# Entry of the global attention started inside the feed-forward stage, half by half

### Which function is being tuned?

```python
def _L0_attn_ref(X, W_qkv, b_qkv, W_out, b_out):
    ...
    qkv = X @ W_qkv + b_qkv
    qkv = qkv.reshape(b, l, H, 3, D)
    Q, K, V = (qkv[..., 0, :], qkv[..., 1, :], qkv[..., 2, :])
    scores = jnp.einsum('bqhd,bkhd->bhqk', Q, K) / scale + alibi
    weights = jax.nn.softmax(scores, axis=-1)
    attn = jnp.einsum('bhqk,bkhd->bqhd', weights, V)
    attn = attn.reshape(b, l, H * D)
    return attn @ W_out + b_out
...
x = x + 0.5 * _L0_ffn_ref(_layernorm(x, axis=-1), ...)
x = x + _L0_attn_ref(_layernorm(x, axis=-1), ...)
x = x + 0.5 * _L0_ffn_ref(_layernorm(x, axis=-1), ...)
```

### What was edited?

The last feed-forward layer ahead of the attention takes in calls of the attention's entry. TensorE does the norm of half 0 after the variance of half 1, its projections after `up(4)`, and its values and row steps 0 and 1 after `down(1)`; ScalarE and VectorE take their parts at matching places of their queues. Row steps of the first pair alternate between banks 2 and 3 and banks 4 and 5 (later 0 and 1), with one step written ahead. The norm of half 1 and row steps 2 and 3 come next, then chunk 0, the projections of half 1, and chunks 1 to 3 between row steps 4 to 11; from chunk 4 on, the next pair's four projections and its row steps (`FIRST_AT`) go between the chunks. The buffers `acc`, `ot` and `aprobs` are laid out ahead of `aqq`, `akk` and `aqm`, in memory that the feed-forward stage shares.

```diff
+            acc = fs("acc", [P, 2, 2, HALF])
+            ot = fs("ot", [P, T])
+            aprobs = fs("aprobs", [P, 3, 2, HALF])
             aqq, akk = ...
-            aprobs = fs("aprobs", [P, 3, 2, HALF])
-            acc = fs("acc", [P, 2, 2, HALF])
-            ot = fs("ot", [P, T])
...
+        FIRST_AT = {5: ROWS[0:1], 6: ROWS[1:3], 7: ROWS[3:5], 8: ROWS[5:7], 9: ROWS[7:9], 10: ROWS[9:10], 11: ROWS[10:11]}
+        ROW_BANK = (2, 4, 2, 4, 2, 0, 2, 0, 2, 0, 2, 0)
+        CEN_BANK, VAR_BANK = (1, 0), (2, 1)
...
# TensorE, blocks of a feed-forward layer
                 variance(1)
...
+                if entry is not None:
+                    entry[0]()
                 up(3)
...
                 up(4)
...
+                if entry is not None:
+                    entry[1]()
                 up(5)
                 if later is None:
                     down(1)
+                if entry is not None:
+                    entry[2](lay)
...
# TensorE, attention
-                def row_scores(g, q, step):
+                def row_scores(g, q, step, bank=2, depth=0):
...
-                    pe.wait_ge(amax_done, g * NR + r)
+                    pe.wait_ge(amax_done, g * NR + r - depth)
...
-                it = s * APAIRS
-                pe.wait_ge(ln_done, (s * LNS + 1 + LAYERS) * 2 + 2)
-                for b in range(2):
-                    for j in range(2):
-                        project(it, 0, j, b, j, (alo_done, it * 4 + 1 + j) if b else None)
-                for b in range(2):
-                    values(it, b, 6 + b)
-                for step in ROWS:
-                    row_scores(it, 0, step)
-                turn_maxima(it, 0, 1, (alo_done, it * 4 + 4))
-                for j in range(2):
-                    scores(it, 0, 0, j, first=True)
-                pair(it, 0, first=True)
...
+                def norm(b, free):
...
+                    mm(psum[:, CEN_BANK[b], :], centre[:, :], x[:, half(b)], start=True, stop=True).then_inc(cen_done, 1)
+
+                def norm_variance(b):
...
+                    mm(psum[:, VAR_BANK[b], :], meanw[:, :], (lsq, rstd)[b][:, b, :], start=True, stop=True).then_inc(
+                        var_done, 1)
+
+                def first_rows(steps):
+                    for r in steps:
+                        row_scores(s * APAIRS, 0, ROWS[r], ROW_BANK[r], 1 if r else 0)
+
+                def entry_norm():
+                    norm(0, None)
+                    norm_variance(0)
+
+                def entry_projections():
+                    pe.wait_ge(ln_done, (s * LNS + 1 + LAYERS) * 2 + 1)
+                    for j in range(2):
+                        project(s * APAIRS, 0, j, 0, j)
+
+                def entry_rows(lay):
+                    it = s * APAIRS
+                    values(it, 0, 0, (alo_done, it * 4 + 1))
+                    first_rows((0,))
+                    pe.wait_ge(u_done, lay * (2 * HT) + 5)
+                    first_rows((1,))
+
+                def first_pair():
...
+                    norm(1, (avcopy_done, it * 2 + 1))
+                    first_rows((2,))
+                    first_rows((3,))
+                    pe.wait_ge(alo_done, it * 4 + 2)
+                    norm_variance(1)
+                    turn_maxima(it, 0, 7, (ymlp_done[1], (s * 2 + 1) * LAYERS))
+                    for j in range(2):
+                        scores(it, 0, 0, j, first=True)
+                    pe.wait_ge(ln_done, (s * LNS + 1 + LAYERS) * 2 + 2)
+                    for j in range(2):
+                        project(it, 0, j, 1, j)
+                    for j in range(2):
+                        scores(it, 0, 1, j)
+                    weighted(it, 0, 0)
+                    values(it, 1, 0, (alo_done, it * 4 + 3))
+                    first_rows((4,))
+                    for j in range(2):
+                        scores(it, 0, 2, j)
+                    weighted(it, 0, 1)
+                    pe.wait_ge(avcopy_done, it * 2 + 2)
+                    first_rows((5, 6))
+                    for j in range(2):
+                        scores(it, 0, 3, j)
+                    weighted(it, 0, 2)
+                    first_rows((7,))
+                    weighted(it, 0, 3)
+                    first_rows((8, 9, 10, 11))
+                    turn_maxima(it, 1, 7, (arow_done, it * 4 + 2))
+                    project(g, 1, 0, 0, 0, (amax_done, it * NR + NR))
+                    for j in range(2):
+                        scores(it, 0, 4, j)
+                    for c in range(4, NCH):
...
# ScalarE, blocks of a feed-forward layer
+                if entry is not None:
+                    entry[0]()
                 gelu(3)
                 gelu(4)
...
+                if entry is not None:
+                    entry[1]()
                 gelu(5)
                 nc.scalar.preload_act_table_set(LN_EXP)
...
# ScalarE, attention
+                def entry_norm():
+                    norm(0)
+
+                def entry_keys():
+                    for j in range(2):
+                        keys(s * APAIRS, 0, j, 0, j)
...
+                def first_pair(cols):
...
+                    norm(1)
+                    maxima(it, 0, 0, 7)
+                    both(it, 0, 0, cols, True)
+                    for j in range(2):
+                        keys(it, 0, j, 1, j)
+                    for c in range(1, 4):
+                        both(it, 0, c, cols, True)
+                    maxima(it, 0, 1, 7)
+                    keys(g, 1, 0, 0, 0)
+                    both(it, 0, 4, cols)
...
# VectorE, blocks of a feed-forward layer
+                if entry is not None:
+                    entry[0](0)
                 scaled(1)
+                if entry is not None:
+                    entry[1](0)
...
                 gated(4)
+                if entry is not None:
+                    entry[2]()
                 gated(5)
                 if later is None:
                     mlp_added(1)
+                if entry is not None:
+                    entry[0](1)
+                    entry[3]()
...
# VectorE, attention
-                ts(x[:, :], x[:, :], about[:, 0:1], None, ALU.add).then_inc(abias_done, 1)
+                def norm(b):
+                    dve.wait_ge(rstd_done, (s * LNS + 1 + LAYERS) * 2 + b + 1)
+                    tt(h[:, half(b)], psum[:, CEN_BANK[b], :], rstd[:, b, :], ALU.mult).then_inc(ln_done, 1)
+                    dve.wait_ge(res_done, s * 4 + b + 1)
+                    ts(x[:, half(b)], x[:, half(b)], about[:, 0:1], None, ALU.add).then_inc(abias_done, 1)
...
+                def entry_parts():
+                    for j in range(2):
+                        parts_of(s * APAIRS, 0, j, 0, j)
+
+                def entry_rows():
+                    biased_values(s * APAIRS, 0, 0, 0)
+                    dve.wait_ge(u_done, (s * (2 * LAYERS) + LAYERS) * (2 * HT))
+                    first_rows((0, 1))
+
+                def first_pair():
...
+                    first_rows((2, 3))
+                    norm(1)
+                    for j in range(2):
+                        parts_of(it, 0, j, 1, j)
+                    biased_values(it, 0, 1, 0)
+                    first_rows(range(4, NR))
+                    parts_of(g, 1, 0, 0, 0)
...
+                return (lambda b: residual(s, 0, b)), norm, entry_parts, entry_rows, rest
```

More of the change, by code:

```diff
@@ L496, in layer, with blocks @@
                 return queries_keys, values, turned, scores, turned_probs, weighted, centred, variance, up, down
-            def blocks(this, lay, below, later):
+            def blocks(this, lay, below, later, entry):
                 (queries_keys, values, turned, scores, turned_probs, weighted, centred, variance, up, down) = this
@@ L652, in output, with pair @@
                     mm(psum[:, bank, :], awo[:, :], ot[:, half(b)], start=True, stop=True).then_inc(awo_done, 1)
-                def pair(it, q, first=False, last=False):
+                def pair(it, q, last=False):
                     def service(c):
@@ L659, in service @@
                             project(g, 1 - q, 0, 0, 1, (arow_done, it * 4 + 2))
-                        if c == 1 and not first:
+                        if c == 1:
                             summed(it - 1, 1, 0, (avcopy_done, it * 2 + 2))
@@ L664, in service @@
                             if not last:
-                                project(g, 1 - q, 1, 0, 0, (alo_done, g * 4 - 1) if first else (arc_done, it * 2))
-                        if c == 3 and not first:
+                                project(g, 1 - q, 1, 0, 0, (arc_done, it * 2))
+                        if c == 3:
                             output(it - 1, 0, 1, (arow_done, it * 4 + 4))
@@ L669, in service @@
                             project(g, 1 - q, 0, 1, 0, (alo_done, g * 4 + 2))
-                        if c == 5 and not first:
+                        if c == 5:
                             output(it - 1, 1, 1, (att_done, it * 2 - 1))
@@ L695, in pair @@
```

(143 more changed lines are left out.)

97 lines of the change are left out of this document (59 added, 38 removed).

### Where does the old version spend its time?

The page is one execution under the profiler, slowest core; times in us unless marked ns, Lnnn a source line. Parts: engine busy times, 40 slices in busy tenths (PEclk is TensorE's granted clock), DMA queues, the critical chain, the costliest instruction groups (busy, mean ns, idle before and its releaser), DMA issues.

```text
span 3156.9 us, 58561 instructions
## 1 busy us (share of the span) xinstructions
PE 2795.0 (89%) x19008; PEld 1665.5 (53%) x19136; DVE 2046.9 (65%) x4307; ACT 2006.4 (64%) x5037; POOL 1219.4 (39%) x1228
## 2 busy tenths in 40 slices
PE   6996999899898799989989879998998987999898
PEld 4663444467566344446656534445665653444565
DVE  7765666477676566657767556665767755666675
ACT  5764666577676466657767646666766764665676
POOL 3331454433332244453343225554324313455432
PEclk8997999899899799999999979998998998999999
DMA  3000111000000011100000001110000001110000
GB/s 109 1 1 20 36 35 33 2 1 2 32 1 1 20 36 35 33 2 1 2 32 1 1 20 36 35 33 2 1 1 32 1 1 33 38 35 19 1 1 8
DMA packets 41277, 58.28 MB, mean 18 GB/s; under 512 B 9168, under 2 KB 30288, under 8 KB 40784
## 3 DMA queue, kind: packets, MB, share of 16 engines
q1 hardware_dynamic: 41040, 55.21, 5.6%
HBM read 53.09 MB, written 2.10 MB: 17 GB/s over the span
## 4 chain that ended last, share of the span: by engine, by line
PE 68%; ACT 12%; DVE 11%; issue 6%; POOL 1%; SPq 0%; DVEq 0%; DMA 0%; ACTq 0%; POOLq 0%
PE psum L632 7%; PE psum L611 6%; PE psum L583 5%; ACT psum L816 5%; PE psum L441 4%; PE psum L613 4%; PE psum L408 4%; PE psum L561 3%; PE psum L423 3%; DVE lsq L1211 3%; PE psum L381 3%; PE psum L492 3%; PE psum L355 3%; PE psum L356 2%; PE psum L357 2%
## 5 line engine op out<-in xcount | busy, mean ns | idle before, releaser
L919 ACT ACTIVATE aprobs<-psum,acol 128x512 f32<-128x512 f32 (+3 forms) x768 | 405.8, 577 | 377.1 <-PE psum L616 287.4
L1211 DVE CUSTOM_DVE_ANT_0 lsq<-psum,arow 128x512 f32<-128x512 f32 (+3 forms) x768 | 397.1, 554 | 273.9 <-PE psum L587 149.4
L310 POOL TENSOR_TENSOR acc<-acc,aprobs 128x512 f32<-128x512 f32 (+3 forms) x512 | 449.0, 900 | 282.7 <-ACT aprobs L919 282.3
L270 POOL TENSOR_TENSOR rot<-rot,tsin 128x512 f32<-128x512 f32 x256 | 327.8, 1282 | 565.3 <-DVE tsin L1027 565.3
L816 ACT ACTIVATE psum<-psum,negm 128x128 f32<-128x128 f32 x1024 | 355.7, 360 | 59.8 <-DVE negm L1038 59.8
L279 POOL TENSOR_TENSOR rot<-rot,rn 128x512 f32<-128x512 f32 x256 | 261.8, 1044 | 256.5 <-ACT rn L801 256.0
L632 PE MATMUL psum<-aprobs,v 128*64 128x512 f32 (+3 forms) x1536 | 330.8, 509 | 0.0
L611 PE MATMUL psum<-aqq,akk 128*128 128x512 f32 (+3 forms) x768 | 321.4, 419 | 4.0 <-ACT aqm L900 4.0
L441 PE MATMUL psum<-pt,vw 64*128 64x128 f32 x2048 | 281.1, 283 | 22.0 <-ACT pt L821 22.0
L441 PEld LDWEIGHTS psum<-pt,vw 64*128 64x128 f32 x2048 | 244.5, 187 | 65.5 <-issue 40.2
L613 PE MATMUL psum<-aqm,akl 96*128 96x512 f32 (+3 forms) x768 | 270.4, 352 | 0.0
(11 more groups left out here) (132 smaller groups left out, 6214.6 us busy)
## 6 DMA issues: line engine op xcount, KB each, us to landing
arow<-a_rows SPq DMA_DIRECT2D x64, 512.0 KB, 4.8
awq<-a_proj SPq DMA_DIRECT2D x64, 64.5 KB, 1.9
xn<-xt SPq DMA_DIRECT2D x5, 512.0 KB, 3.3
tab<-tables SPq DMA_DIRECT2D x2, 1024.0 KB, 9.4
awv<-a_val SPq DMA_DIRECT2D x32, 64.0 KB, 3.8
abv<-a_bv SPq DMA_DIRECT2D x32, 64.0 KB, 3.9
awo<-a_out SPq DMA_DIRECT2D x32, 64.0 KB, 1.8
out<-x SPq DMA_DIRECT2D x4, 512.0 KB, 2.7
```

Source lines behind the costliest of these rows:

```text
L270: nc.gpsimd.tensor_tensor(r, r, tsin[:, i, :], ALU.add).then_inc((addq_done, addk_done)[i], 1)
L310: nc.gpsimd.tensor_tensor(to, to, new, ALU.add).then_inc(acc_done[j], 1)
L919: fn(aprobs[:, c % 3, j, 0:qn], psum[:, 4 + j, 0:qn], ACT.Exp, bias=acol[:, q, j, kb:kb + 1], scale=D ** -0.5).then_inc(ap_done[j], 1)
L1211: last = nc.vector.tensor_tensor_reduce(junk[:, j, 0:kn], psum[:, 2 + j, 0:kn], arow[:, j, k:k + kn], 1.0, -3e38, ALU.add, ALU.max, accum_ ...
```

### What were the times without the change?

| | before |
|---|---|
| time, median of 3 runs | 3157.61 us (3157.2 to 3159.94) |
| the profiled execution: its time / its span | 3158.68 us / 3156.9 us |
| granted TensorE clock, mean of the span | 0.954 |
| busy TensorE matmul / VectorE / ScalarE / GpSimd | 2795.0 / 2046.9 / 2006.4 / 1219.4 us |
| share of the chain that ended last: TensorE / ScalarE / VectorE / issue | 68% / 12% / 11% / 6% |

### What did the forecast say?

The prediction took a chain of hand-overs, not an engine, to bound the four global-attention entries. A gain of 18 us an entry, 72 us over four, gave 3157.6 - 72 = 3086 us, range 3060 to 3120.

### Faster or slower?

Change in run time: -1.6%.

The changed kernel takes 3107.75 us (median of four runs, 3102.61 to 3110.84) beside 3158.58 us for the kernel before, a ratio of 0.9837 with a 95% interval of 0.982 to 0.9855: 51 us faster, where 72 were forecast. The profiled execution took 3110.84 us, with a span of 3109.0 us and a mean granted clock of 0.960; it is the slowest of the four.

The account below looks back on a forecast made before the run.

Parts of the forecast that it names:

- That a chain of hand-overs and no engine bounds the entry: Global attention's four entries: hand-overs bound them; in the row steps 11.1 us of row maxima stand beside 11.4 us idle VectorE.
- The feed-forward stage ends 4 us later, since two tiles are split ahead of the last gate: End of the feed-forward stage: three VectorE operations of about 0.75 us each per tile split delay it 4 us, to near 1030.
- Chunk 0 near 1038 instead of 1069: First score chunk: four row steps and the norm of half 1 take about 7 us after the feed-forward stage ends near 1030.
- Splits of half 1 and values 8 us, eight row steps 13 us, chunk 4 near 1062 instead of 1083: Between chunks 0 and 4: these two, plus 3 us for turning maxima and keys, put chunk 4 near 1062 us.
- The tail, the work from chunk 4 on, takes 3 us more: Chunk 4's tail, 35.2 us of TensorE work: projections and rows pushed into it add 3 us.
- 18 us an entry: Net gain claimed for each global-attention entry, 72 us over four entries.
- Starting chunks 0 to 3 before the late row steps: First pair's entry: score chunks 0 to 3 start before rows 4 to 11 exist; no separate size given.
- Nothing outside the entries changes: Whole kernel: the sum took only the four entries' 72 us off 3157.6 us, with no term for other stages.
- The way to the other side: Entry: in-order queues hold chunk 4 back, late gate and fuller tail cost 4 + 3 us each, about 3185 us; slower 0.05.

### Why the forecast had the direction and the range, and where its sum failed

The main cause of the 51 us is shown: the entry of the global attention, four times an execution, takes 73.8 us instead of 88.8, 60 us in all. It is counted from the start of the last feed-forward layer's half-0 MLP addition to the start of the first pair's half-0 normalisation. It is shorter because half 0 is normalised, projected and split between the gates of the feed-forward stage, and because the row steps use two pairs of banks with one step written ahead. With the first undone alone the entry took 83.0 us, with the second undone alone 81.8, and with chunks 0 to 3 put behind the row steps 76.7. The three undoings cost 9.2, 8.0 and 2.9 us. Ahead of chunk 4's scores they cost 8.0, 7.5 and 3.0 us of the 21.6 us by which chunk 4 starts sooner; the entry as a whole gained only 15.0, as 6.6 us were lost behind chunk 4. The entries behind the first two means differ by up to 4.5 and 6.4 us.

Point by point:

- *That a chain of hand-overs and no engine bounds the entry* held. VectorE stood idle for 11.4 us before 22 maxima, and for 3.2 us before 24 after the change; with the steps in turn again it was 10.1.
- *The feed-forward stage ends 4 us later, since two tiles are split ahead of the last gate* held as a number, for a reason that was half of it: the last MLP addition starts 19.2 us into the entry instead of 15.2, but the last gate (VectorE's product `u` that the half-1 down products wait for) ends only 2.3 us later. Another 1.6 us came from the down products behind it, 4.47 us instead of 2.84, in a stretch at a granted clock of 0.72. The forecast had no such term, so that the 4 us fitted is in part luck.
- *Chunk 0 near 1038 instead of 1069*, in the time of the kernel before: its first score came 27.4 us into the entry, which is 1037.0. Held.
- *Splits of half 1 and values 8 us, eight row steps 13 us, chunk 4 near 1062 instead of 1083*: measured 49.4 us into the entry, which is 1059.1, 3 us sooner than forecast. The row steps took 11.3 us, of which VectorE was busy 9.05. But 1083 was misread: in the kernel before, 1083.2 us is the start of chunk 5's scores, and chunk 4's start at 1080.66, 71.0 us into the entry. The forecast counted 2.5 us too many as gained.
- *The tail, the work from chunk 4 on, takes 3 us more* failed, and is the term of the sum that was mis-sized. From chunk 4's scores to the first normalisation the change costs 24.4 - 17.8 = 6.6 us, and up to the half-1 normalisation 6.4. The forecast took this stretch for TensorE's, as it was before (34.08 of 35.2 us busy at full clock). But keys and splits of four tiles instead of three now meet in chunks 4 to 7, and TensorE waits: 1.13 us for exponentials that stand behind keys on ScalarE, and 1.54 us for a row maximum that stands behind a split on VectorE. It is idle 2.3 us longer in the stretch. It is also busy 4.3 us longer, with 78 matmuls instead of 79, at a granted clock of 0.87 instead of 1.00: chunk 4 now follows a wait of 2.54 us for the last row maxima, and the clock was low again behind the 1.54 us. With the second pair's row steps put later, so that chunk 6 has one of them instead of two, that wait and the low clock behind it were gone and the tail was 3.5 us shorter, of which 2.0 came back in the chunks behind. With 2.5 us of copies moved from ScalarE to GpSimd the tail was 0.9 us shorter in three entries; in the fourth the clock did not fall behind the same wait, and it was 2.4 us shorter. What the rest of the 6.6 us is made of was not taken apart by a run.
- *18 us an entry* came out as 15, 60 us instead of 72 over four entries: 2.5 us were the misread start of chunk 4 and 3.6 us the tail, less 2.9 us by which chunk 4 came sooner than forecast. That the errors offset in part is luck.
- *Starting chunks 0 to 3 before the late row steps* was named as part of the gain, and is the smallest: 2.9 us an entry. With the chunks behind the row steps ScalarE stood idle for 11.05 us, but the steps themselves were done 3 us sooner without the chunks among them.
- *Nothing outside the entries changes* was taken for granted by the sum, and failed by 12.7 us in the profile. In the changed kernel the feed-forward stage behind the attention took 220.3, 220.3, 223.7 and 223.7 us where it had taken 219.2 to 219.4, with the same instructions, at a granted clock down to 0.93. In one execution of the kernel with copies on GpSimd it took 219.1, 223.6, 219.1 and 219.5. In the kernel with those row steps put later it took 219.1 to 219.4 in all four, with the buffers laid out as in the changed one, so the layout alone does not cause it. The 60.4 us of the entries less these 12.7 are the 47.7 us by which the profiled execution is shorter; the medians differ by 51. That the clock was lower in the longer passes is shown; what makes it fall in one pass and not in the next is not, and no kernel was run for it.
- *The way to the other side*, that chunks, row steps and splits wait for each other in turn until chunk 4 starts no earlier than before, did not come: chunk 4 starts 21.6 us sooner, counted from the entry's start.

### What carries over to other kernels?

Work of the next stage put between the gates of the last one can be worth more than twice what it delays: 4 us later there, 13 us sooner behind. When a prologue is compressed, its work meets in the chunks that follow; cost those chunks engine by engine and in queue order, since a full stage of TensorE can turn into one that waits for ScalarE and VectorE and runs at a lower clock: 17.8 us became 24.4 here. Before a row of a trace is taken as the start of a stage, tell from the tile widths and the order of the queue which chunk it is; one chunk off was 2.5 us an entry here. And read a gain in the stage that was edited: about half of what the two variants of the tail seemed to gain over the changed kernel (6.8 of 13.5 us and 11.1 of 20.8 in the profiles) lay in a feed-forward stage that neither touched, whose time went with the clock.

### What did the runs show of the hardware?

In the profiles of the kernel before, the changed kernel and the one with copies moved to GpSimd, the same instructions of a feed-forward stage took 219.1 to 223.7 us, as the granted clock fell to its lower level (1.2 instead of 2.4 GHz) for a shorter or a longer time. In one execution of the changed kernel TensorE waited 1.38 us for the same copy, 193.7 us into a pass that took 220.3 us and into one that took 223.7 us; in the 5 us from 195 us on, the clock was 1.00 in the first and 0.55 in the second. Likewise, in the kernel with copies moved to GpSimd, a wait of 1.54 us in the attention was followed by the lower clock in three entries (sums of 1.80 us in the second) and by full clock in the fourth (1.08 us). The Trainium skill's page "TensorE: Matmul & The Clock Gate" (What's actually happening) says that the activity window behind the clock runs free and does not start anew with the kernel, so that the point of change varies. The two passes agree with that, but no run here shows that this is what set them apart.

GpSimd took 1.27 us for a product of 64 partitions by 512 that ScalarE does as a copy in 0.63 us, from its timeline in the kernel with the copies moved:

```profile
1044.59 1.27 POOL L265 TENSOR_TENSOR aqm<-aqq,ones 64x512 fp32r<-64x512 f32 x1 [10.55 <-DVE aqq L1364]
```

The entry was still 1.4 us shorter; GpSimd had stood idle for 10.55 us ahead of this one, the first of four.
